# The weights' split on GpSimd moved from the end of its round to between the second and the third scatter

**Profiler page.** One profiled execution on the slowest core, in us unless ns is written; L12 is line 12 of the kernel. 1 busy time (PEld: TensorE's weight loads), 2 busy tenths in 40 slices (PEclk: granted clock), 3 DMA queues, 4 the chain that ended last, 5 costly groups with the idle time before them and its releaser, 6 DMA issues.

```text
span 716.5 us, 14685 instructions
## 1 busy us (share of the span) xinstructions
PE 598.8 (84%) x3993; PEld 451.0 (63%) x3993; DVE 536.1 (75%) x1588; ACT 461.8 (64%) x872; POOL 426.8 (60%) x485
## 2 busy tenths in 40 slices
PE   8799998998988989999787887769999999999200
PEld 7566766666666667666555766547887777787100
DVE  6789899988989799989647785356777777767264
ACT  3376776776766767676659876367877877877000
POOL 5323347777676676777775688754656556656600
PEclk9999999999999999999969999989999999999655
DMA  5655535554534545544165669767788677775099
GB/s 134 174 142 151 150 97 156 157 160 140 160 103 149 169 125 154 152 121 135 61 193 171 181 196 219 205 187 226 234 236 248 206 232 241 221 237 178 8 377 325
DMA packets 107571, 127.33 MB, mean 178 GB/s; under 512 B 19950, under 2 KB 86010, under 8 KB 106497
## 3 DMA queue, kind: packets, MB, share of 16 engines
q1 hardware_dynamic: 89600, 105.34, 50.3%
q0 software_dynamic: 9088, 16.94, 7.0%
q10 hardware_dynamic: 8832, 4.46, 2.1%
HBM read 69.26 MB, written 33.72 MB: 144 GB/s over the span
## 4 chain that ended last, share of the span: by engine, by line
PE 29%; issue 6%; POOL 6%; DMA 5%; DVE 4%; ACT 3%; SPq 2%; another core or an unknown queue 0%; DVEq 0%; POOLq 0%; ACTq 0%
PE ps_max L1006 3%; PE ps_max L1007 3%; PE ps_max L1008 3%; DMA probs<-comb 3%; PE ps_route L1057 3%; POOL slots L608 2%; POOL comb L677 2%; PE ps_av L885 2%; PE ps_st L1008 2%; PE ps_st L1006 2%; PE ps_st L1007 2%; PE ps_proj L1065 1%; PE ps_st L867 1%; ACT k_stack L805 1%; DMA comb<-probs,gate_row 1%
## 5 line engine op out<-in xcount | busy, mean ns | idle before, releaser
L677 POOL DMA_INDIRECT comb<-probs,gate_row x156 | 155.9, 1000 | 95.5 <-issue 40.8
L706 ACT ACTIVATE probs<-ps_st 128x512 f32<-128x512 f32 x256 | 146.2, 593 | 94.3 <-PE ps_st L867 76.8
L1096 DVE TENSOR_REDUCE row_max<-ps_max 128x2 f32<-128x512 f32 x256 | 173.6, 685 | 32.5 <-PE ps_max L855 28.2
L608 POOL DMA_INDIRECT slots<-y_row,slot_idx x128 | 126.7, 990 | 69.2 <-issue 35.9
L1365 DVE TENSOR_TENSOR k_stack<-probs,k_stack 128x512 fp32r<-128x512 f32 x156 | 107.9, 691 | 65.8 <-ACT k_stack L805 47.5
L855 PE MATMUL ps_max<-k_stack,q_stack 96*128 96x256 f32 x512 | 127.8, 332 | 30.0 <-DVE row_max L1096 21.6
L855 PEld LDWEIGHTS ps_max<-k_stack,q_stack 96*128 96x128 f32 x512 | 78.7, 190 | 78.7 <-DVE row_max L1096 43.0
L867 PE MATMUL ps_st<-q_stack,k_stack 128*128 128x256 f32 x512 | 107.7, 294 | 6.2 <-ACT probs L706 4.9
L867 PEld LDWEIGHTS ps_st<-q_stack,k_stack 128*128 128x128 f32 x512 | 80.1, 193 | 13.3 <-ACT probs L706 6.7
L885 PE MATMUL ps_av<-probs,v_aug 128*32 128x256 f32 x1024 | 71.4, 398 | 0.0
L802 ACT ACTIVATE probs<-ps_st,b_cur 128x512 f32<-128x512 f32 x78 | 55.1, 707 | 21.9 <-issue 11.9
(11 more groups left out here) (180 smaller groups left out, 1266.8 us busy)
## 6 DMA issues: line engine op xcount, KB each, us to landing
q_stack<-w_split SPq DMA_DIRECT2D x78, 512.0 KB
probs<-slots SPq DMA_DIRECT2D x39, 260.0 KB
q_stack<-q_hi SPq DMA_DIRECT2D x64, 128.0 KB, 2.4
k_stack<-k_hi SPq DMA_DIRECT2D x64, 128.0 KB, 2.5
probs<-comb SPq DMA_DIRECT2D x8, 1024.0 KB, 7.9
X<-in_L_attn_x_dram SPq DMA_DIRECT2D x16, 256.0 KB
q_stack<-q_lo SPq DMA_DIRECT2D x32, 128.0 KB, 2.5
k_stack<-k_lo SPq DMA_DIRECT2D x32, 128.0 KB, 2.6
```

Of the source, the lines that this page charges most:

```text
L608: pool.indirect_dma_start(slots, bass.IndirectOffsetOnAxis(slot_idx[par_s][:, k, c:c + 1], 0), y_row[par_s][k][:, c, :], None).then_inc(sc ...
L677: pool.indirect_dma_start(comb_rows, bass.IndirectOffsetOnAxis(gate_row[r][:, c, 1:2].bitcast(I32), 0), res[r][:, c * P:(c + 1) * P], None ...
L706: act.activation(probs[slot % 2][:, h, :, :], ps_st[h % 2][:], ACT.Exp, scale=DK ** -0.5).then_inc(exp_done, 1)
L1096: dve.tensor_reduce(row_max[slot % 2][:, sc, 2 * hp:2 * hp + 2], ps_max[k % 2][:], AX.X, ALU.max).then_inc(smax_reduced, 1)
```

**Starting point.**

| what | value |
|---|---|
| median of 3 runs | 723.51 us (723.32 to 723.8) |
| profiled execution | 718.24 us, of which the span is 716.5 us |
| PE busy | 598.8 us (84%) |
| DVE busy | 536.1 us (75%) |
| ACT busy | 461.8 us (64%) |
| POOL busy | 426.8 us (60%) |
| POOL high splits (L577) | 16 of 1165 ns mean, 18.6 us |
| POOL low splits (L580) | 16 of 1409 ns mean, 22.6 us |
| POOL scatters to slots (L608) | 128 of 990 ns mean, 126.7 us |

**Computes.**

```python
x = x + attn(_layernorm(x), Wq, bq, Wk, bk, Wv, bv, gamma, beta)   # attn normalises once more
x = x + ffn(_layernorm(x), centroids, W1, b1, W2, b2)

def attn(x, ...):                       # D = 128, H = 8, dk = 16, v has 128 columns a head
    q, k, v = heads(xn @ Wq + bq), heads(xn @ Wk + bk), heads(xn @ Wv + bv)
    p = softmax(q @ k.T / sqrt(dk))     # 256 x 256 for each batch and head
    att = p @ v                         # B, H, S, D
    return att.reshape(S, B, D, H).sum(axis=-1).reshape(B, S, D)

def ffn(u, ...):                        # E = 8, TOP_K = 2, DFF = 512
    gates = sigmoid(u @ centroids.T)    # the two largest kept, divided by their sum
    h = gelu(einsum('nd,edf->enf', u, W1) + b1)
    outs = einsum('enf,efd->end', h, W2) + b2
    return einsum('ne,end->nd', gates, outs)
```

**Modification.** The four splits stood behind all else in POOL's round. Now the first two scatters of the round come first, then the split, then the other two scatters and the rest. Nothing else is changed; the waits go along with their operations.

```diff
-                scatter(0, 4)
-                if nb:
-                    ... (att_n, X1)
-                if ln2:
-                    ... (rstd2, shift2)
-
+                scatter(0, 2)
                 if t.r == 1 and t.expert(0) is not None:
                     wait(pool, w1_saved, 32 * t.i)
                     wait(pool, raw1_loaded, 16 * (t.i + 1))
                     split_hi(0).then_inc(w1_hi_ready, 1)
...
                 if t.r == 0 and t.expert(1) is not None:
                     wait(pool, w2_hi_ready, t.i)
                     split_lo(1).then_inc(w2_lo_ready, 1)
+                scatter(2, 4)
+                if nb:
+                    ... (att_n, X1)
+                if ln2:
+                    ... (rstd2, shift2)
```

More of the change, by code:

```diff
@@ L611, in scatter @@
                             pause()
-                scatter(0, 4)
+                scatter(0, 2)
+                if t.r == 1 and t.expert(0) is not None:
+                    wait(pool, w1_saved, 32 * t.i)
+                    wait(pool, raw1_loaded, 16 * (t.i + 1))
+                    split_hi(0).then_inc(w1_hi_ready, 1)
+                if t.r == 2 and t.expert(0) is not None:
+                    wait(pool, w1_hi_ready, t.i + 1)
+                    split_lo(0).then_inc(w1_lo_ready, 1)
+                if t.r == 3 and t.expert(0) is not None:
+                    wait(pool, w2_saved, 32 * t.i)
+                    wait(pool, raw2_loaded, 16 * (t.i + 1))
+                    split_hi(1).then_inc(w2_hi_ready, 1)
+                if t.r == 0 and t.expert(1) is not None:
+                    wait(pool, w2_hi_ready, t.i)
+                    split_lo(1).then_inc(w2_lo_ready, 1)
+                scatter(2, 4)
                 if nb:
@@ L633, in body @@
                     pool.tensor_tensor(shift2[:], neg_mean2[:], rstd2[:], ALU.mult).then_inc(shift2_ready, 1)
[L635 to L648, removed]
                 if t.fixed and t.i == -1:
```

**Predicted.** It took POOL not to be the attention stage's bottleneck, as it waits for VectorE's variance. Odd rounds plus 3 us, even rounds plus 1 us, shifting margins minus 1 us: plus 3 us, 726.5 us, range 721.5 to 731.5.

**Effect.** Slower: a run takes 4.7% more time than it did.

The changed kernel is slower: 757.48 us (median of 10, 747.72 to 764.57) against 720.80 us for the kernel before beside it (median of 10, 717.76 to 726.25). The ratio is 1.0472, 95% interval 1.0424 to 1.0521, so about 36.7 us are lost. The profiled execution took 754.15 us.

The account below looks back on a forecast made before the run.

Parts of the forecast that it names:

- Clearing the end of POOL's round buys nothing: Attention stage, end of POOL's round: POOL idles 1.37 us there awaiting VectorE's variance, so removing the split gains nothing.
- In odd rounds ScalarE starts y_row later: Fourteen odd rounds with LayerNorm 2: shift2 comes later, ScalarE's y_row start slips about 0.9 us each, some 12 us.
- A quarter of that, 3 us, reaches TensorE: Odd rounds: ScalarE can catch up during its 61.7 us of waits for the scores' products; 3 us reach TensorE.
- In even rounds the later X1 costs VectorE about 0.25 us: Twelve even rounds: low split of 1.57 us against 1.32 us margin before VectorE's statistics; a third gets through, 1 us.
- What moves is the latency inside the round: Attention rounds: everything behind the scatters (normalised attention, X1, rstd2, shift2) comes one split later, 1.28 us in odd rounds.
- The rival: parted scatters interfere less with the placements: Scatters in two pairs disturb q and k placements less: 0.15 us gained per round, 28 rounds, near 719.5 us; faster 0.2.

**Why the prediction had the direction and missed the size.**

The forecast was 726.5 us in 721.5 to 731.5, about 3 us slower. Measured were 757.48 us, 36.7 us slower than the 720.80 us of the kernel before beside it. The main cause is a collision between two engines that the forecast had no term for. At its new place the low split (the subtraction that makes `w_lo`) runs while VectorE writes the gates into y_row in even rounds, and it holds VectorE for 1.3 to 2.0 us in all eleven such rounds from 124 to 370 us. With VectorE's small operations made earlier in the round, and POOL's order left as changed, the kernel took 727.90 us against 727.33 before, ratio 1.0003 (0.9972 to 1.0033); the same edit on the kernel before gave 0.9999. The forecast had the direction by luck: the later shift2 and X1, on which it rested, carry no loss that the runs show.

Point by point:

- *Clearing the end of POOL's round buys nothing, since the next rstd waits for VectorE's variance.* The trace bears it out: the wait is still there (0.80 us in the round shown, after 1.37 before), and it is the same 43 us over the span. But the step went too far: with the high splits alone cleared from the end the kernel was 1.4% faster (last point).
- *In odd rounds ScalarE starts y_row later, some 12 us in all.* Right in size: its waits for shift2 rose from 2.3 to 13.7 us.
- *A quarter of that, 3 us, reaches TensorE.* No cost of it was seen. With VectorE's operations made earlier ScalarE waited 13.3 us for shift2 and the time was that of the kernel before; with the high splits alone moved it waited 12.5 us and the kernel was faster than before (0.9857, 0.9806 to 0.9907). A cost of 3 us can still hide there, since moving the high splits also brings a gain (last point).
- *In even rounds the later X1 costs VectorE about 0.25 us.* In the round read it cost nothing: X1 ended at 200.52 and the statistics on it began at 203.84, a margin of 3.3 us where it had been 1.32, as VectorE itself had fallen behind. With VectorE's operations made earlier, where it had not fallen behind, its statistics waited for X1 no more often than before: once in the whole span.
- *What moves is the latency inside the round.* This is the step that failed: it put the hold of VectorE at nothing. An operation that is moved also gets other neighbours in time, and the forecast never asked which VectorE operations run beside the split at the new place. A row of the kernel before gave the warning: in the round from which the odd-round numbers were read, VectorE's small `picked` ran beside the high split (157.34 to 158.62 us), took 0.89 us and ended at 158.67; one pair of rounds later, clear of the split, it took 0.17.

```profile
157.78 0.89 DVE L1144 TENSOR_TENSOR picked<-chosen 128x32 bf16<-128x32 f32 x1
158.67 0.68 DVE L1096 TENSOR_REDUCE row_max<-ps_max 128x2 f32<-128x512 f32 x1
...
180.19 0.17 DVE L1144 TENSOR_TENSOR picked<-chosen 128x32 bf16<-128x32 f32 x1
```

- *The rival: parted scatters interfere less with the placements, and the kernel is faster.* No row gives its 0.15 us a round; in 28 rounds they make 4.2 us, which is 719.3 us and not 719.5. With the high splits alone moved the kernel was faster, but that doesn't show this reason: in the same run `picked` fell from 428 to 188 ns in the mean, clear of the high split, which is 3.6 us over 15 of them. What else is in its gain wasn't isolated.

How a hold of 1.3 to 2.0 us became 34.0 us over eleven pairs of rounds is read from the trace, not from a run of its own. The one pair with a hold at full clock took 22.49 us, and 21.28 us before. That 1.2 us, eleven times, is some 13 us (an estimate from a single pair). The rest stands in pairs at a lowered clock: 23.3 to 24.1 us at a mean granted clock of 0.93, 26.5 and 27.0 us at 0.81. These are stretches partly at 1.2 GHz behind TensorE's stops: in the round shown TensorE stood still from 195.30 to 197.44 us, and its granted clock, 1.00 until then, was 0.50 from 197.66 to 201.06 us. With fills in place of the low split VectorE was held as well, TensorE stopped for 1.64 us in the round shown, and the kernel was only 0.9% slower than before (0.6 to 1.3). No run parted the hold from the clock, so their shares stay estimates.

How the two moves add up was not settled either. The low splits alone cost 1.4% (0.5 to 2.4), the high ones alone gain 1.4%, both together cost 4.7%. A part of it shows in the profiled execution with the low splits alone moved. In four of its eleven even rounds the hold came behind the row maximum that TensorE waits for, and not ahead of it: there TensorE had no stop above 1 us, and the pairs of rounds took 20.1 to 21.7 us at full clock. In the other seven TensorE stopped for 1.9 to 2.9 us and the pairs took 22.1 to 27.0 us. With both moved all eleven holds came ahead of the row maximum. Another part stays open: on one chip the kernel took 716.96 us with the high splits alone moved and 727.90 us with both moved and VectorE's operations made earlier, though no product was held there. So the new place of the low splits seems to cost some 11 us beside the collision, and no run shows by what.

The Trainium skill, "SBUF — State Buffer", section "Who interferes with whom", says that VectorE and GpSimd share one pair of SBUF ports under an exclusive lock: a VectorE operation with two SBUF inputs contends with a GpSimd one that reads SBUF, not with one that only writes, and `tensor_scalar` can enter modes that use both ports and contends then. The runs agree in three places. The product with two inputs was held by the split (1.89 us) and passed beside fills (0.15 us). The `tensor_scalar` behind it was held by the fills (1.99 us), though no run shows which mode it ran in. The reduction over one tile passed (0.15 us).

**What to carry to other kernels.**

Before moving a POOL operation, list what VectorE does at the new place, not only who waits for the result: an operation of 0.15 us there can be held for the whole POOL operation, and everything behind it in VectorE's order with it. In the trace such a hold shows no idle time and no releaser; it shows as one long execution of a group whose others are short, ending with the POOL operation, so compare each group's longest with its shortest. A hold ahead of what TensorE waits for was the one that cost most here. Where the POOL operation has to stay, moving the small VectorE operations by one unit of work, and the slot selection by two, brought back the time of the kernel before. Moving only the high splits, and leaving the low ones at the end of the round, gave the fastest kernel here (716.96 us against 727.33).

**What the hardware showed that was not expected.**

The hold begins before POOL's operation does by the records. The product started at 194.68 and would have been done by 194.9, yet it was held until 196.57, though the split is recorded from 195.26. The product's start was up to 0.63 us ahead of the split's (146.51 against 147.14). A scatter was under way meanwhile (194.28 to 195.24), but a scatter with another scatter behind it did not hold the product: in the kernel before it took 0.21 us beside one. The Trainium skill, "Perfetto Trace Analysis", section "GPSIMD Engine Instruction", says that the recorded start of a GpSimd operation that reads is its read, after it has begun to execute, and that its span is unreliable. The lead of 0.63 us fits that, but no run here shows when the operation really began.

A `tensor_scalar` of 128x4 elements with one input in SBUF was held as long as the product with two: 1.83 us by the split and 1.99 us by fills that read nothing.
